# Full attention with keys and queries made in one stationary, row maxima from 16-bit products alone, and the value bias moved behind the output projection

### What is the reference?

```python
b, s, _ = x.shape                    # the 4 x 1024 tokens of the layer, D_IN = 128
scale = D_HEAD ** (-0.5)             # H = 8 heads, D_HEAD = 64
qk = x @ W_qk + b_qk
qk = qk.reshape(b, s, H, D_HEAD, 2)
q, k = (qk[..., 0], qk[..., 1])
v = (x @ W_v + b_v).reshape(b, s, H, D_HEAD)
sim = jnp.einsum('bihd,bjhd->bhij', q, k) * scale
attn = jax.nn.softmax(sim, axis=-1)
o = jnp.einsum('bhij,bjhd->bihd', attn, v)
o = o.reshape(b, s, V_DIM)
y = _layernorm(o @ W_out + b_out, ln_gamma, ln_beta)
return (y + x) * RSQRT2
```

### What does the change do?

- Keys and queries of a head come from one stationary of 128 columns (keys in the first 64, queries in the last 64), so that one product of three matmuls per half of the tokens makes both; ScalarE and VectorE split both in one instruction each.
- Four copies by DMA in each unit (64 partitions by 1024 columns, 16 bit) put the parts where the matmuls want them: the queries' high part to both halves of `QH`, the keys' high part to the second half of `K1`, the low part of the keys to `KH`.
- The row maxima are taken of the product of the high parts alone. A block has a contraction of 64 rows, and the blocks of the two halves of the keys stand in the two halves of TensorE's rows. The maximum is rounded to 16 bit and is no longer split.
- The value bias, multiplied by the output matrix, is added to the bias of the output once, so that VectorE no longer adds it tile by tile; ScalarE copies the values out.
- The order on TensorE, ScalarE and VectorE changes: the first score tile of a unit waits for the maxima only before its low products, and the copy of the output's high part stands before the fifth exponential.

The diff, cut to its core:

```diff
+                for m in range(HB // 2):
+                    ins = nc.tensor.matmul(psC[:], bvW[:, m, :], w32[2][:, m * D:(m + 1) * D], start=(m == 0), stop=(m == HB // 2 - 1))
+                ins.then_inc(bv_out, 1)
...
-        row_bank = lambda s, i: (psO[s][:], psA[:, 1], psA[:, 0])[i % 3]
+        row_bank = lambda s, i: (psA[:, 1], psA[:, 0], psO[s][:])[i % 3 if i < 2 * KT - 1 else 1]
...
+            @block.sync
+            def _(sp):
+                K, Q = slice(0, DB), slice(DB, P)
+
+                def copies(u, s):
+
+                    sp.wait_ge(kq_hi, 2 * u + 2)
+                    sp.dma_start(QH[K, s], KH[Q, s]).then_inc(qh_copied, 16)
+                    sp.dma_start(QH[Q, s], KH[Q, s]).then_inc(qh_copied, 16)
+                    sp.dma_start(K1[Q, s], KH[K, s]).then_inc(kh_copied, 16)
+                    sp.wait_ge(kq_low, 2 * u + 2)
+                    sp.wait_ge(qh_copied, 32 * u + 32)
+                    sp.dma_start(KH[Q, s], QL[K, s]).then_inc(kl_copied, 16)
...
+                def make_kq(u, a):
+                    if a == 1:
+                        pe.wait_ge(kq_low, 2 * u + 1)
+                    three(psA[:, 1], [x[:, ds(head(u), 1), :] for x in wkq], tokens(u, a * HALF, HALF)).then_inc(kq_done, 1)
...
+                def rows(u, s, t, first=False):
+
+                    if t == 0:
+                        pe.wait_ge(qh_copied, 32 * u + 32)
+                        pe.wait_ge(kh_copied, 16 * u + 16)
+                        pe.wait_ge(kq_low, 2 * u + 2)
+                        pe.wait_ge(v_out, KT + u)
+                        if not first:
+                            pe.wait_ge(recip_done, u - 1)
                     else:
-                        pe.wait_ge(recip_done, u - 1)
-                    three(psA[:, 1 - a], [x[:, ds(head(u), 1), :] for x in wq], tokens(u, a * HALF, HALF)).then_inc(q_done, 1)
-
-                def rows(u, s, i):
-
-                    t, a = i // 2, i % 2
-                    if i == 0:
-                        pe.wait_ge(q_hi, 2 * u + 1)
+                        pe.wait_ge(max_done, 2 * KT * u + 2 * t - (1 if t < KT - 1 else 0))
+                    if t == 1:
                         pe.wait_ge(normed, u + 1)
-                    elif i < 3:
-                        pe.wait_ge(q_split, 2 * u + i)
-                    else:
-                        pe.wait_ge(max_done, 2 * KT * u + i - 2)
-                    nc.tensor.matmul(row_bank(s, i), QH[:, s, t * P:(t + 1) * P], KH[:, s, a * HALF:(a + 1) * HALF],
-                                     start=True, stop=True).then_inc(rows_done, 1)
+                    for a in range(2):
+                        d = slice(DB * a, DB * (a + 1))
+                        keys = (KH, K1)[a]
+                        ins = nc.tensor.matmul(row_bank(s, 2 * t + a), QH[d, s, t * P:(t + 1) * P],
+                                               keys[d, s, a * HALF:(a + 1) * HALF], start=True, stop=True)
+                    ins.then_inc(rows_done, 2)
...
+                def scores(u, s, t):
                     keys = slice(t * P, (t + 1) * P)
-                    for a in halves:
+                    pe.wait_ge(exp_done, KT * u + t + 1)
+                    if t == 0:
+                        pe.wait_ge(kl_copied, 16 * u + 16)
+                    for a in range(2):
                         q = slice(a * HALF, (a + 1) * HALF)
                         nc.tensor.matmul(psS[t % 2][:, a], KH[:, s, keys], QH[:, s, q], start=True, stop=False)
+                    if t == 0:
+                        pe.wait_ge(max_row, 2 * u + 2)
+                    for a in range(2):
+                        q = slice(a * HALF, (a + 1) * HALF)
                         ins = nc.tensor.matmul(psS[t % 2][:, a], K1[:, s, keys], QL[:, s, q], start=False, stop=True)
-                    if 1 in halves:
-                        ins.then_inc(scores_done, 1)
+                    ins.then_inc(scores_done, 1)
...
+                def next_kq(u):
+
+                    pe.wait_ge(max_done, 2 * KT * u - 3)
+                    make_kq(u, 0)
 
                 def unit(u, s, first=False, more=2):
 
                     n, o = u + 1, 1 - s
+                    scores(u, s, 1)
                     if more:
-                        make_q(n, 0)
+                        make_kq(n, 1)
                     if not first:
-                        if more:
-                            pe.wait_ge(k_split, 2 * n + 2)
                         denominators(u - 1)
-                    scores(u, s, 1)
                     values(u, s, 0)
                     scores(u, s, 2)
                     values(u, s, 1)
+                    if more:
+                        pe.wait_ge(kq_low, 2 * n + 2)
+                        make_v((KT + u) % NT)
                     scores(u, s, 3)
                     if more:
-                        make_q(n, 1, first)
+                        rows(n, o, 0, first)
                     values(u, s, 2)
                     for t in range(4, KT):
                         if more:
-                            rows(n, o, 4 * t - 16)
-                        scores(u, s, t, (0,))
-                        if more:
-                            rows(n, o, 4 * t - 15)
-                        scores(u, s, t, (1,))
-                        if more:
-                            rows(n, o, 4 * t - 14)
+                            rows(n, o, 2 * t - 7)
+                        scores(u, s, t)
+                        if more and t < KT - 1:
+                            rows(n, o, 2 * t - 6)
                         values(u, s, t - 1)
-                        if more:
-                            rows(n, o, 4 * t - 13)
                     if more == 2:
-                        next_k(n + 1, 0, max_done, 2 * KT * (n + 1) - 2)
+                        next_kq(n + 1)
                     if more:
                         max_rows(n)
                     values(u, s, 7)
-                    if more == 2:
-                        pe.wait_ge(k_split, 2 * n + 3)
-                        make_v((KT + 1 + u) % NT)
-                        next_k(n + 1, 1, max_row, 2 * n + 2)
                     if more:
                         scores(n, o, 0)
...
+                def hi(u, s, a):
+                    act.wait_ge(kq_done, 2 * u + a + 1)
+                    nc.scalar.activation(KH[:, s, a * HALF:(a + 1) * HALF], psA[:, 1], ACT.Identity,
+                                         bias=bkq[:, ds(a * HB + head(u), 1)]).then_inc(kq_hi, 1)
 
                 def row(u, s):
                     act.wait_ge(max_row_done, u + 1)
-                    for a, at in enumerate((MROW, MROW2)):
-                        nc.scalar.activation(QL[MROW:MROW + 2, s, a * HALF:(a + 1) * HALF], psA[at:at + 2, 0],
+                    act.wait_ge(kl_copied, 16 * u + 16)
+                    for a, at in enumerate(MROWS):
+                        nc.scalar.activation(QL[0:2, s, a * HALF:(a + 1) * HALF], psA[at:at + 2, 0],
                                              ACT.Copy).then_inc(max_row, 1)
...
+                def take_v(i, src=psA[:, 1]):
+                    act.wait_ge(v_done, i + 1)
+                    nc.scalar.activation(Vb[:, ds(i % (2 * KT), 1)], src.rearrange("p (h d) -> p h d", d=DB)[:, None],
+                                         ACT.Copy).then_inc(v_out, 1)
...
                     exp(u, s, 0)
                     if more:
-                        hi(n, o, 0, QH, bq, q_done, q_hi)
+                        hi(n, o, 1)
                     exp(u, s, 1)
                     exp(u, s, 2)
+                    if more:
+                        take_v(KT + u)
                     exp(u, s, 3)
-                    if more:
-                        hi(n, o, 1, QH, bq, q_done, q_hi)
-                    exp(u, s, 4)
                     if not first:
                         out_hi(u - 1, o)
+                    exp(u, s, 4)
                     exp(u, s, 5)
                     if more:
                         copy_v(n, o)
                     exp(u, s, 6)
                     exp(u, s, 7)
                     if more == 2:
-                        hi(n + 1, s, 0, KH, bk, k_done, k_hi)
+                        hi(n + 1, s, 0)
                     if more:
                         row(n, o)
-                    if more == 2:
-                        hi(n + 1, s, 1, KH, bk, k_done, k_hi)
...
+                def low(u, s, a):
+                    dve.wait_ge(kq_hi, 2 * u + a + 1)
                     q = slice(a * HALF, (a + 1) * HALF)
-                    nc.vector.scalar_tensor_tensor(KH[DB:P, s, q], psA[DB:P, 1 - a], bk[DB:P, ds(head(u), 1)], KH[DB:P, s, q],
-                                                   ALU.add, ALU.subtract).then_inc(k_split, 1)
-
-                def k_copy(u, s):
-                    nc.vector.tensor_copy(K1[0:DB, s, :], KH[0:DB, s, :]).then_inc(k_copied, 1)
-
-                def v_bias(i, src=psA[:, 1]):
```

(147 more changed lines are left out.)

50 lines of the change are left out of this document (11 added, 39 removed).

### What did one profiled run look like?

One profiled execution on the slowest core, in us unless ns is written; L12 is line 12 of the kernel. 1 busy time (PEld: TensorE's weight loads), 2 busy tenths in 40 slices (PEclk: granted clock), 3 DMA queues, 4 the chain that ended last, 5 costly groups with the idle time before them and its releaser, 6 DMA issues. The chain is left out here.

```text
span 1888.5 us, 38956 instructions
## 1 busy us (share of the span) xinstructions
PE 1444.0 (76%) x12094; PEld 804.1 (43%) x12094; DVE 1383.8 (73%) x2740; ACT 975.2 (52%) x1957; POOL 1197.2 (63%) x857
## 2 busy tenths in 40 slices
PE   4568888426989059999999999999999974249891
PEld 2356666425989022222222222222222233248891
DVE  6979999574777486777777777877777766836774
ACT  2279999225767025555555555555555520337671
POOL 5577676547716535677766767766767726577346
PEclk9889999557999569999999999999999987579996
DMA  4334000238977200000000000000000000068783
GB/s 145 78 76 161 0 0 0 94 101 258 310 224 240 74 2 1 1 0 0 0 0 0 0 0 0 0 0 0 0 0 0 1 1 4 1 215 294 245 278 86
DMA packets 92692, 136.39 MB, mean 72 GB/s; under 512 B 23480, under 2 KB 69048, under 8 KB 92088
## 3 DMA queue, kind: packets, MB, share of 16 engines
q1 hardware_dynamic: 68280, 101.96, 17.7%
q0 software_dynamic: 8192, 16.79, 2.7%
q10 hardware_dynamic: 16128, 16.46, 2.5%
HBM read 90.05 MB, written 35.55 MB: 67 GB/s over the span
## 5 line engine op out<-in xcount | busy, mean ns | idle before, releaser
L1629 POOL TENSOR_TENSOR bh_Es<-bh_Es,bh_E 128x1024 f32<-128x1024 f32 x186 | 437.0, 2349 | 20.6 <-POOL full_OTl L1978 6.6
L1814 ACT ACTIVATE bh_E<-bh_psS 128x1024 f32<-128x1024 f32 x256 | 262.2, 1024 | 278.5 <-PE bh_psS L1697 278.4
L1708 PE MATMUL bh_psO<-bh_E,bh_V 128*64 128x512 f32 x1024 | 276.2, 618 | 0.1
L1899 DVE TENSOR_REDUCE bh_Mx<-bh_psA 128x1 f32<-128x512 f32 x320 | 207.3, 680 | 21.4 <-PE bh_psA L1675 21.4
L1696 PE MATMUL bh_psS<-bh_QH,bh_KH 128*128 128x512 f16 x512 | 196.1, 383 | 0.4 <-ACT bh_QL L1806 0.4
L1697 PE MATMUL bh_psS<-bh_QL,bh_K 128*128 128x512 f16 x512 | 194.9, 381 | 0.0
L1626 POOL TENSOR_TENSOR bh_Es<-bh_E 128x1024 f32<-128x1024 f32 x31 | 73.0, 2354 | 190.7 <-ACT bh_E L1814 165.2
L1248 POOL DMA_INDIRECT scratch_xs<-f_XS,f_slot x128 | 135.4, 1058 | 38.8 <-issue 38.8
L450 POOL TENSOR_TENSOR a_Qx<-band_Q,band_headm 128x1024 f16<-128x1024 f16 x64 | 121.1, 1892 | 59.6 <-PE a_psS L611 59.6
L485 ACT ACTIVATE a_E<-a_psS,a_nb 128x128 f32<-128x128 f32 x512 | 149.0, 401 | 8.2 <-DVE a_nb L524 8.2
L1899 DVE TENSOR_REDUCE bh_Mx<-bh_psO 128x1 f32<-128x512 f32 x192 | 130.5, 680 | 11.5 <-PE bh_psO L1675 11.5
(11 more groups left out here) (396 smaller groups left out, 4372.6 us busy)
## 6 DMA issues: line engine op xcount, KB each, us to landing
f1m_wbuf<-scratch_wblk SPq DMA_DIRECT2D x53, 514.0 KB
f2m_wbuf<-scratch_wblk SPq DMA_DIRECT2D x53, 514.0 KB
f1m_xs<-scratch_xs SPq DMA_DIRECT2D x53, 128.0 KB, 5.0
scratch_y<-f1m_ysb ACTq DMA_DIRECT2D x53, 128.0 KB
f2m_xs<-scratch_xs SPq DMA_DIRECT2D x53, 128.0 KB
scratch_y<-f2m_ysb ACTq DMA_DIRECT2D x53, 128.0 KB
scratch_xs<-a_zeros SPq DMA_DIRECT2D x2, 1920.0 KB
scratch_xs<-a_zeros SPq DMA_DIRECT2D x1, 2944.0 KB
```

Of the source, the lines that this page charges most:

```text
L1629: engine.tensor_tensor(Es[:], Es[:], E[:, t, :], ALU.add).then_inc(summed, 1)
L1708: ins = nc.tensor.matmul(psO[s][DB * a:DB * (a + 1), :], V[:, s, t, :], E[:, t, a * HALF:(a + 1) * HALF], start=(t == 0), stop=(t == KT - 1))
L1814: nc.scalar.activation(E[:, t, :], psS[t % 2][:].rearrange("p a q -> p (a q)"), ACT.Exp, scale=SCALE_B).then_inc(exp_done, 1)
L1899: nc.vector.tensor_reduce(Mx[:, i // 2, i % 2:i % 2 + 1], row_bank(s, i), AX_X, ALU.max).then_inc(max_done, 1)
```

### How fast was the old version?

| what | value |
| --- | --- |
| time, median of 3 runs (lowest to highest) | 1890.49 us (1885.96 to 1891.58) |
| time of the profiled execution | 1890.3 us |
| its span | 1888.5 us |
| busy over the span: TensorE, VectorE, GpSimd, ScalarE | 76%, 73%, 63%, 52% |
| busy from 760 to 1460 us, within the loop over units: TensorE, VectorE, GpSimd, ScalarE | 650.82, 539.29, 501.97, 364.44 us of 700 |
| TensorE clock granted, 760 to 1460 us | 1.00 |
| a copy of 64 KB from SBUF to SBUF in the banded attention, from issue to landing | 2.0 us |

### Faster or slower?

Run time went down by 4.1%.

The kernel takes 1811.4 us (median of 4 runs, 1809.97 to 1813.23) against 1890.45 us before (1885.96 to 1891.58): a ratio of 0.9587, 95% interval 0.9569 to 0.9604, so 79 us less. The time lies within the range, 23 us above the figure forecast.

The account below looks back on a forecast made before the run. VectorE's ring of about 22.5 us was taken to set the loop's period, above TensorE's 21: 25.85 - 22.5 = 3.35 us, times 31 units = 104 us saved, giving 1788 us, range 1758 to 1822.

Parts of the forecast that it names:

- the first sum: TensorE, per unit: six projection matmuls and eight row slots removed at 0.22 us each, 1.3 + 1.7 = 3.0 us.
- the term for the projections: TensorE, per unit: six of the twelve projection matmuls removed at 0.22 us from start to start, 1.3 us.
- row blocks that run side by side: TensorE, per unit: if the two row blocks run side by side, eight of sixteen row slots go, 1.7 us.
- VectorE's ring sets the period, and the two savings do not add up in full: Loop: VectorE's chain of reductions, reciprocal, products, row, first tile, projection and split takes about 22.5 us, above TensorE's 21.
- TensorE's sum of matmul work: TensorE, per unit: about 21 us of matmul work left after 3.0 us is removed.
- the ring's term for VectorE: VectorE, per unit: 16 reductions of 0.68 us (0.64 from start to start), a reciprocal of 3.34, two products of 1.41.
- The remainder of the ring: After VectorE's reductions, reciprocal and products: row, first tile, projection and split, 7.5 us of the 22.5.
- The gap at the unit's end: TensorE's wait for the maxima's split and the row: dropping the split and filling the wait save about 2 us together.
- copies landing 7 us late: Every unit, the other side: rows and VectorE start late, period about 26 us, time about 1900 us; slower had chance 0.03.

### Why was the prediction right, and where it was too low?

**The main cause.** The kernel became 79 us faster (1890.45 to 1811.4 us) because TensorE has 14 matmul slots (512 columns, 0.22 us from one start to the next) fewer in a unit of the loop: six of the projections of keys and queries, and eight of the row blocks, which now run in pairs. With those slots put back, and the value bias, the unsplit maxima and the new orders left as changed, the kernel took 1896.05 us, 84 us more than the changed one: 43 us for the row blocks (1857.04 us with them alone) and 41 us for the projections. These differences, and those below, are of each kernel's ratio to the kernel before, timed with it on the same chip, and so they differ by some us from those of the times. Six projection slots of 0.22 us in 31 units are 41 us, so at the places where they stand, ahead of the transposed maxima and ahead of the split that the reciprocal follows, they are paid in full. The kernels with full-width row blocks also wait 0.8 us a unit for a copy by DMA, but mostly where TensorE otherwise waits for VectorE: by the starts of the reductions and row blocks that follow, about 3 us of the 43 at most. The 84 us are the price of the slots with the rest of the change in place; what they would give alone, in the order of before, was not run.

**The direction was right, and of the first sum the term for the projections.** The prediction counted 1.3 us a unit for the projections and 1.7 us for row blocks that run side by side. They do run side by side: two blocks of 64 rows start at 1004.75 us both and take 0.39 us each. The matmul behind a pair starts 0.32 us after it, where it starts 0.22 us after a block over all 128 rows. The Trainium skill, TensorEngine Tiling (Array Packing), section Key Properties, says that tiles work independently of each other, and that a change of the tiling mode drains the engine. The trace agrees with the first by those equal starts; the 0.32 us fit the second but do not show a drain by themselves.

**The row blocks gave 1.4 us a unit, not 1.7.** That is the 43 us over 31 units. With pairs, a step of two pairs, one score tile and one value tile takes 2.62 us; with full-width blocks in the same order it takes 2.94. In those 2.62 us VectorE makes four reductions, 0.65 us from start to start, without idling, where it waited 0.36 us a step for TensorE before. So even with cheaper pairs the step could not have become much shorter; TensorE's timeline lists no wait in it either, so that both engines are full. The Trainium skill, TensorEngine Tiling (Array Packing), section PSUM Bottleneck, says that tiling speeds up TensorE but not the emptying of PSUM. The trace agrees: VectorE, which reduces the blocks out of PSUM, has no time left in the step.

**"VectorE's ring sets the period, and the two savings do not add up in full" was half right.** The ring is the chain from a unit's reciprocal through the reductions, the row of the maxima, the next first score tile and the projection's split to the next reciprocal. The prediction set TensorE's sum of matmul work, 21 us, against a ring through VectorE of 22.5 us, as if TensorE had slack. But the ring goes through TensorE's queue: both projection halves, the row blocks and the first score tile stand on it. The step that failed is to take an engine's total for its slack. Had that slack been there, row blocks made one after the other would have cost 9 to 19 us; they cost 49 (1863.46 us). With all 14 slots put back, 3.0 us of work met 1.55 us of waits a unit and still cost 2.7 us a unit, so that little of those waits could be used.

**The figure was 23 us too low because the ring's term for VectorE was too small.** The period is 23.34 us, not 22.5, which over 30 periods is 25 us. Reductions, reciprocal and products were counted at 10.2, 3.34 and 1.41 us (for both products together, as the trace has them), about 15.0 us. In the changed kernel the stretch from the start of a reciprocal (997.42) to the end of the last reduction (1013.50) takes 16.1 us: 0.2 us between the reciprocal and the products, 0.2 us from them to the first reduction, 0.5 us of waiting for the last pair, and the steps of 0.65. The remainder of the ring was nearly right: 22.5 us less 15.0 leaves 7.5 us for it, and it took 7.3 us to the next reciprocal at 1020.81.

**The gap at the unit's end closed, but in the changed kernel no gain from that is left to see.** About 2 us of it were to be won by the unsplit maxima and the later wait for the row together. With the split alone taken out, the kernel before became 26 us faster (1869.08 us). With the split alone put back, the changed kernel became 2 us slower, within the interval: without the split its maxima lie ready for 1.1 us before TensorE transposes them. TensorE still waits about 1.55 us a unit in place of 1.8, before for the split of the maxima and of the keys, now for VectorE ahead of the row blocks and for ScalarE's row. With all matmuls back the rest of the change was 0.3% slower than the kernel before; how that divides between the unsplit maxima, the new orders, the copies and the moved bias was not measured. That waits are still to be had is shown by the transposes and the row's copy put ahead of the next projection: 1800.76 us, 15 us less than the change, with no work removed.

**The copies by DMA were in time.** They started about 2.5 us into the unit (1020.02, when the first tile ended at about 1017.5), and the trace has no wait of the row blocks for them in the changed kernel; the first pair's weight load waited up to 0.5 us for ScalarE's copy of the values. The slower kernel that copies landing 7 us late would have made did not come about.

```profile
1020.02 0.46 SPq L1649 DMA_DIRECT2D bh_QH<-bh_KH  x1
...
1020.52 0.60 SPq L1650 DMA_DIRECT2D bh_QH<-bh_KH  x1
...
1021.16 0.60 SPq L1651 DMA_DIRECT2D bh_K<-bh_KH  x1
```

### What carries over to other kernels?

When an engine is nearly always busy, what is taken from it counts until the next engine in the same step is full: compare the step's two sides (here matmuls against four reductions) before adding up savings. A total below the period is not slack if the engine's queue carries part of the chain from one unit to the next; ask for each removed instruction who waits behind it. To price the parts of a change, put each back into the changed kernel: the split that was worth 26 us in the old order was worth nothing measurable in the new one.

### What did the runs show of the hardware?

- At a granted clock of 1.00, a pair of 64-row blocks by 512 columns starts together, takes 0.39 us and lets the next 128-row matmul start after 0.32 us. Two such blocks on the same 64 rows start 0.22 us apart, and the next matmul follows 0.31 us behind the second; two blocks over all 128 rows start 0.22 us apart with the next matmul 0.22 us behind. So a pair saves 0.12 us of a 0.22 us slot; the other 0.1 us stands at the change from 64 rows to 128.
- In the changed kernel SyncE's queue takes 0.46 to 0.60 us to issue one copy of 128 KB between SBUF partitions, so that the first three of a unit's four copies leave over 1.7 us (1020.02 to 1021.76); no wait shows for it, since the row blocks came later.
